# DLRM tower: eight outputs of layers 2 and 3 multiplied and clipped per g on VectorE, added up in PSUM by TensorE

**Trace summary.** The page is one execution under the profiler, slowest core; times in us unless marked ns, Lnnn a source line. Parts: engine busy times, 40 slices in busy tenths (PEclk is TensorE's granted clock), DMA queues, the critical chain, the costliest instruction groups (busy, mean ns, idle before and its releaser), DMA issues.

```text
span 61.0 us, 833 instructions; the slowest of 8 cores (59.0 to 61.0 us)
## 1 busy us (share of the span) xinstructions
PE 44.4 (73%) x299; PEld 17.2 (28%) x299; DVE 41.7 (68%) x61; ACT 25.5 (42%) x75; POOL 39.4 (65%) x39
## 2 busy tenths in 40 slices
PE   0000455628456999999999999999989969994940
PEld 0000141303123214242314433266321522322800
DVE  2000005996999999999999999364999799803040
ACT  5301219662826601753037000001999799905000
POOL 1288768887688879999999997002996599300000
PEclk9999999999999999999999999999999997559999
DMA  0046532434334333058500000000000000000000
GB/s 0 5 124 121 107 116 86 110 105 129 86 86 124 113 107 86 0 92 354 226 1 0 0 0 0 0 11 0 0 5 0 0 5 0 0 0 0 0 0 0
DMA packets 1240, 3.36 MB, mean 55 GB/s; under 512 B 450, under 2 KB 596, under 8 KB 1236
## 3 DMA queue, kind: packets, MB, share of 16 engines
q0 software_dynamic: 768, 2.10, 13.2%
q1 hardware_dynamic: 468, 1.21, 6.2%
HBM read 3.30 MB, written 0.00 MB: 54 GB/s over the span
## 4 chain that ended last, share of the span: by engine, by line
PE 48%; POOL 17%; ACT 14%; DMA 7%; issue 7%; DVE 4%; DVEq 0%; ACTq 0%
PE work_bank L335 28%; POOL X L228 17%; ACT X L266 8%; PE turn_bank L366 6%; DMA X<-in_tbl,ids_sb 4%; ACT XT L266 4%; PE turn_bank L428 3%; PE turn_bank L311 3%; PE turn_bank L352 3%; DMA ids_sb<-in_ids 3%; PE turn_bank L360 1%; PE work_bank L424 1%; PE turn_bank L419 1%; DVE squares L490 1%; DVE XT L206 1%
## 5 line engine op out<-in xcount | busy, mean ns | idle before, releaser
L453 DVE TENSOR_TENSOR vec_pairs<-turn_bank,XT 128x1792 f32<-128x1792 f32 (+8 forms) x17 | 26.9, 1642 | 9.2 <-ACT XT L253 9.2
L228 POOL DMA_INDIRECT X<-in_tbl,ids_sb x16 | 15.4, 963 | 6.8 <-issue 4.6
L311 PE MATMUL turn_bank<-early_sb,X 128*128 128x128 f32 x32 | 9.3, 410 | 12.3 <-DMA X<-in_tbl,ids_sb 12.2
L234 POOL TENSOR_TENSOR pool_pairs<-XT 128x1280 f32<-128x1280 f32 (+3 forms) x5 | 14.5, 2940 | 0.1
L335 PE MATMUL work_bank<-vec_pairs,early_sb 128*32 128x512 f32 (+1 forms) x116 | 13.9, 582 | 0.0
L253 ACT ACTIVATE XT<-turn_bank 128x256 f32<-128x256 f32 x16 | 5.8, 381 | 11.7 <-PE turn_bank L311 11.7
L366 PE MATMUL turn_bank<-filler 128*128 128x512 bf16 x29 | 9.5, 448 | 1.0 <-ACT XT L266 0.4
L311 PEld LDWEIGHTS turn_bank<-early_sb,X 128*128 128x128 f32 x32 | 4.6, 194 | 18.6 <-DMA X<-in_tbl,ids_sb 9.6
L206 POOL TENSOR_TENSOR X<-z,proj_pool 128x256 f32<-128x256 f32 (+1 forms) x6 | 4.4, 769 | 4.6 <-DVE z L470 4.6
L266 ACT ACTIVATE X<-X,late_sb 128x256 f32<-128x256 f32 x10 | 5.0, 496 | 1.2 <-DVE X L206 1.2
L335 PEld LDWEIGHTS work_bank<-vec_pairs,early_sb 128*32 128x32 f32 x116 | 3.7, 116 | 5.7 <-issue 5.6
(11 more groups left out here) (63 smaller groups left out, 33.7 us busy)
## 6 DMA issues: line engine op xcount, KB each, us to landing
late_sb<-in_late SPq DMA_DIRECT2D x1, 978.0 KB
X<-in_tbl,ids_sb POOLq DMA_INDIRECT x16, 2.8
early_sb<-in_early SPq DMA_DIRECT2D x1, 184.5 KB, 2.6
ids_sb<-in_ids SPq DMA_DIRECT2D x1, 8.0 KB, 1.7
b_sb<-in_b SPq DMA_DIRECT2D x1, 1.0 KB
mlp_in<-in_dense_t SPq DMA_DIRECT2D x1, 8.0 KB, 6.0
out_y<-y_row SPq DMA_DIRECT2D x1, 0.5 KB
```

The costliest lines, as they stand in the source:

```text
L228: pool.indirect_dma_start(X[:, f, :], None, tables[f][:, :], bass.IndirectOffsetOnAxis(ap=ids_sb[:, f:f + 1], axis=0)).then_inc(gathered[f ...
L234: pool.tensor_tensor(pool_pairs[:, at:at + n, :], XT[:, k:k + 1, :].to_broadcast([P, n, HB]), XT[:, j:j + n, :], ALU.mult).then_inc(pool_d ...
L311: last = pe.transpose(turn_bank[f % TB][:, P * h:P * h + P], X[:, f, P * h:P * h + P], ident)
L453: vec.tensor_tensor(vec_pairs[:, at:at + n, :], turn_bank[k % TB][:, None, 0:HB].to_broadcast([P, n, HB]), XT[:, j:j + n, :], ALU.mult).th ...
```

**Starting point.**

- median of 3 runs: 63.35 us (63.0 to 63.92)
- profiled execution, its own time: 62.83 us
- its span, slowest core (core 4): 61.0 us
- spans of the eight cores: 59.0 to 61.0 us
- VectorE busy: 41.7 us, 68%
- ScalarE busy: 25.5 us, 42%
- GpSimd busy: 39.4 us, 65%
- TensorE busy (products): 44.4 us, 73%
- granted TensorE clock, core 4, 51 to 54.5 us: 0.53
- the same stretch, each other core: 1.00

**Reference program.**

```python
def layers(x, Ws, bs):            # x: (B, 16, 256)
    xk, outs = x, []
    for i in range(3):
        z = einsum('bfe,bge->bfge', x, xk).reshape(B, 256, 256)
        z = einsum('bcl,oc->bol', swapaxes(z, 1, 2), Ws[i]) + bs[i][None, :, None]
        z = sum(relu(z), axis=-1)                     # (B, 16)
        outs.append(z)
        xk = broadcast_to(z[:, :, None], (B, 16, 256))
    return concatenate(outs, axis=1)

h = concatenate([layers(e, Ws, bs), dense_ctx], axis=1)   # 64 columns
h = maximum(h @ W_top1 + b_top1, 0)                       # 512
h = maximum(h @ W_top2 + b_top2, 0)                       # 256
y = h @ W_top3
```

**Patch.** Outputs 0 to 7 of both layers no longer go through `term_product`. For each g VectorE makes max(z[g] * p[o, f], -bias[o]) for all eight at once (128 elements). TensorE adds these blocks up, two in one product of 256 columns against the identity, into a PSUM region that starts with 8 times the bias. A reduction on VectorE then gives the eight sums. VectorE writes terms of output 8 only, and ScalarE sums outputs 8 to 15. GpSimd writes those of 9 to 15. In layer 3 it writes the part of g = 12 to 15 ahead of the rest. The filler products of this part now stand between the passes.

```diff
-VEC_CHUNKS = [(0, 1), (1, 2), (3, 2), (5, 3)]
-POOL_CHUNKS = [(8, 1), (9, 1), (10, 2), (12, 2), (14, 1), (15, 1)]
-ACT_SUMS = [0, 1, 2, 3, 4, 5, 6, 7, 14, 15]
-VEC_SUMS = [8, 9, 10, 11, 12, 13]
+FOLD = 8
+FW = FOLD * F
+ACT_SUMS = [8, 12, 13, 14, 15, 9, 10, 11]
+VEC_TERM = 8
+POOL_CHUNKS = [(12, 1), (13, 1), (14, 1), (15, 1), (9, 1), (10, 2)]
+POOL_EARLY = (12, 16)
+POOL_OUT = (9, 16)
+G_ORDER = [list(range(F)), [8, 12, 13, 14, 15, 9, 10, 11] + list(range(FOLD))]
+HEAD_START = 2
...
+        clips = [vec_pairs[:, F // 2 * l:F // 2 * l + F // 2, :] for l in range(LAYERS)]
+        z1T_ps = turn_bank[4][0:O, N2:N2 + P]
+        fold_ps = [sum_bank[:, N2:N2 + 2 * FW], zT_ps[:, N2:N2 + 2 * FW]]
...
             for o, n in POOL_CHUNKS:
                 term_product(pool, 0, o, n, proj_pool).then_inc(terms_pool, 1)
+            g, end = POOL_EARLY
+            pool.wait_ge(z_of_act, 1 + max(ACT_SUMS.index(o) for o in range(g, end)))
+            term_product(pool, 1, POOL_OUT[0], POOL_OUT[1] - POOL_OUT[0], proj_pool, g, end).then_inc(terms_pool, 1)
             pool.wait_ge(z_of_act, len(ACT_SUMS))
-            pool.wait_ge(z_of_vec, len(VEC_SUMS))
+            pool.wait_ge(z_of_vec, 1)
             for o, n in POOL_CHUNKS:
-                term_product(pool, 1, o, n, proj_pool).then_inc(terms_pool, 1)
+                term_product(pool, 1, o, n, proj_pool, 0, g).then_inc(terms_pool, 1)
...
+            def fold(l, i):
+                return pe.matmul(fold_ps[l], ident, clips[l][:, i, :], start=False, stop=(i == F // 2 - 1))
...
-            pe.matmul(hidden2_ps, ones[:, :], b2_sb[:, :], start=True, stop=False)
+            for l in range(LAYERS):
+                pe.matmul(fold_ps[l], eights[:, :], rows_sb[:, N2 + 2 * FW * l:N2 + 2 * FW * l + 2 * FW], start=True,
+                          stop=False)
             pe.wait_ge(z1_ready, 1)
-            pe.matmul(zT_ps[0:O, 0:P], z[:, 0:O], ident, start=True, stop=True).then_inc(z_turned, 1)
-            fill(sum_bank, 3)
-            for done in range(1, len(ACT_SUMS)):
-                pe.wait_ge(z_of_act, done)
-                fill(sum_bank, 1 + done % 2)
-            pe.wait_ge(zT_copied, 1)
-            pe.wait_ge(dense_in, 16)
-            for c in range(C1):
-                pe.matmul(hidden1_ps[c], w1_a[:, c, :], mlp_in[:, :], start=True, stop=False)
-            for done in range(len(ACT_SUMS) + 2, 2 * len(ACT_SUMS)):
-                pe.wait_ge(z_of_act, done)
-                fill(sum_bank, 1 + done % 2)
+            pe.matmul(z1T_ps, z[:, 0:O], ident, start=True, stop=True).then_inc(z_turned, 1)
+            pe.matmul(hidden2_ps, ones[:, :], rows_sb[:, 0:N2], start=True, stop=False)
+            for i in range(F // 2):
+                pe.wait_ge(clips_ready, 2 * i + 2)
+                last = fold(0, i)
+                if i < F // 2 - 1:
+                    fill(turn_bank[3], 1)
+            last.then_inc(folded, 1)
+            fill(turn_bank[3], 1)
+            for i in range(F // 2):
+                pe.wait_ge(clips_ready, F + 2 * i + 2)
+                last = fold(1, i)
+                if i in (2, 3):
+                    pe.wait_ge(zT_copied, 1)
+                    pe.wait_ge(dense_in, 16)
+                    for c in (2 * i - 4, 2 * i - 3):
+                        pe.matmul(hidden1_ps[c], w1_a[:, c, :], mlp_in[:, :], start=True, stop=False)
+                elif i < F // 2 - 1:
+                    fill(turn_bank[3] if i < 2 else sum_bank, 1)
+            last.then_inc(folded, 1)
...
+            def clip_terms(l, i):
+                g = G_ORDER[l][i]
+                vec.scalar_tensor_tensor(
+                    clips[l][:, i // 2, FW * (i % 2):FW * (i % 2) + FW].rearrange("p (o f) -> p o f", f=F), proj_turned[:, l, 0:FOLD, :],
+                    z[:, O * l + g:O * l + g + 1], bias_neg[:, l, 0:FOLD, None].to_broadcast([P, FOLD, F]),
+                    ALU.mult, ALU.max).then_inc(clips_ready, 1)
+
+            def sum_folded(l):
+                vec.wait_ge(folded, l + 1)
+                vec.tensor_reduce(z[:, O * (l + 1):O * (l + 1) + FOLD],
+                                  fold_ps[l].rearrange("p (t o f) -> p o t f", t=2, f=F), mybir.AxisListType.XY,
+                                  ALU.add).then_inc(z_of_vec, 1)
...
-            for o, n in VEC_CHUNKS:
-                term_product(vec, 0, o, n, proj_turned).then_inc(terms_vec, 1)
-            vec.wait_ge(bias_ready, 2)
-            for o in VEC_SUMS:
-                sum_term(0, o)
+            term_product(vec, 0, VEC_TERM, 1, proj_turned).then_inc(terms_vec, 1)
+            vec.wait_ge(bias_ready, 1)
+            for i in range(F):
+                clip_terms(0, i)
+            for i in range(HEAD_START):
+                vec.wait_ge(z_of_act, i + 1)
+                clip_terms(1, i)
+            sum_folded(0)
             vec.wait_ge(z_of_act, len(ACT_SUMS))
-            vec.wait_ge(z_of_vec, len(VEC_SUMS))
-            for o, n in VEC_CHUNKS:
-                term_product(vec, 1, o, n, proj_turned).then_inc(terms_vec, 1)
-            for o in VEC_SUMS:
-                sum_term(1, o)
+            vec.wait_ge(z_of_vec, 1)
+            term_product(vec, 1, VEC_TERM, 1, proj_turned).then_inc(terms_vec, 1)
+            for i in range(HEAD_START, F):
+                clip_terms(1, i)
+            sum_folded(1)
```

More of the change, by code:

```diff
@@ L83, in chunk_of, with dlrm_tower @@
     return next(i for i, (first, n) in enumerate(chunks) if first <= o < first + n)
-def dlrm_tower(nc, ids, dense_t, tables, early, late, b2, out):
+def dlrm_tower(nc, ids, dense_t, tables, early, late, rows, out):
     fp32, i32 = mybir.dt.float32, mybir.dt.int32
@@ L105, in dlrm_tower @@
         late_sb = sb("late_sb", [P, l_width])
-        b2_sb = sb("b2_sb", [1, N2])
+        rows_sb = sb("rows_sb", [1, N2 + LAYERS * 2 * FW])
         ones = sb("ones", [1, P])
+        eights = sb("eights", [1, P])
         filler = sb("filler", [P, BANK], mybir.dt.bfloat16)
@@ L123, in dlrm_tower @@
         bias_neg = sb("bias_neg", [P, LAYERS, O])
-        bias_all = sb("bias_all", [P, LAYERS, O])
         mlp_in = sb("mlp_in", [2 * O, P])
@@ L187, in dlrm_tower @@
         z1_ready = sem("z1_ready")
+        clips_ready = sem("clips_ready")
+        folded = sem("folded")
         terms_vec = sem("terms_vec")
@@ L203, in dlrm_tower, with term_product @@
         block = ctx.enter_context(nc.Block())
-        def term_product(engine, l, o, n, of_p):
+        def term_product(engine, l, o, n, of_p, g=0, end=F):
             return engine.tensor_tensor(
-                terms[l][:, o:o + n, :].rearrange("p o (g f) -> p o g f", g=F),
-                z[:, None, O * l:O * l + O, None].to_broadcast([P, n, O, F]),
-                of_p[:, l, o:o + n, None, :].to_broadcast([P, n, O, F]), ALU.mult)
+                terms[l][:, o:o + n, F * g:F * end].rearrange("p o (g f) -> p o g f", f=F),
+                z[:, None, O * l + g:O * l + end, None].to_broadcast([P, n, end - g, F]),
+                of_p[:, l, o:o + n, None, :].to_broadcast([P, n, end - g, F]), ALU.mult)
         @block.sync
@@ L217, in _ @@
             sp.dma_start(late_sb[:, :], late[:, :]).then_inc(late_in, 16)
-            sp.dma_start(b2_sb[:, :], b2[:, :]).then_inc(late_in, 16)
+            sp.dma_start(rows_sb[:, :], rows[:, :]).then_inc(late_in, 16)
             sp.dma_start(mlp_in[O:2 * O, :], dense_t[:, :]).then_inc(dense_in, 16)
@@ L238, in _ @@
             pool.tensor_scalar(bias_neg[:, :, :], bias12, -1.0, None, ALU.mult).then_inc(bias_ready, 1)
-            pool.tensor_scalar(bias_all[:, :, :], bias12, float(FF), None, ALU.mult).then_inc(bias_ready, 1)
             pool.wait_ge(proj_ready, 1)
@@ L261, in sum_terms @@
                 for o in sums:
-                    if o < POOL_CHUNKS[0][0]:
-                        act.wait_ge(terms_vec, len(VEC_CHUNKS) * l + chunk_of(VEC_CHUNKS, o) + 1)
+                    if o == VEC_TERM:
+                        act.wait_ge(terms_vec, l + 1)
                     else:
-                        act.wait_ge(terms_pool, len(POOL_CHUNKS) * l + chunk_of(POOL_CHUNKS, o) + 1)
+                        act.wait_ge(terms_pool, (len(POOL_CHUNKS) + 1) * l + chunk_of(POOL_CHUNKS, o) + 1)
                     act.activation(terms[l][:, o, :], terms[l][:, o, :], ACT.Relu, bias=bias12[:, l, o:o + 1],
@@ L291, in _ @@
             act.wait_ge(z_turned, 1)
-            act.activation(mlp_in[0:O, :], zT_ps[0:O, 0:P], ACT.Copy).then_inc(zT_copied, 1)
+            act.activation(mlp_in[0:O, :], z1T_ps, ACT.Copy).then_inc(zT_copied, 1)
             sum_terms(1, ACT_SUMS)
@@ L398, in _ @@
             pe.wait_ge(late_in, 32)
-            pe.wait_ge(ones_set, 1)
-            pe.matmul(hidden2_ps, ones[:, :], b2_sb[:, :], start=True, stop=False)
+            pe.wait_ge(ones_set, 2)
+            for l in range(LAYERS):
+                pe.matmul(fold_ps[l], eights[:, :], rows_sb[:, N2 + 2 * FW * l:N2 + 2 * FW * l + 2 * FW], start=True,
```

(25 more changed lines are left out.)

**Estimate beforehand.** TensorE's fp32 passes with fillers were taken to bound both layers: +2.4 us at full clock, 1.4 on a core already delayed by fillers, +1.9 expected. That gave 65.2 us, range 62.7 to 66.6.

**Outcome.** The kernel now needs 10.4% more time.

The kernel before took 63.17 us (median of 4 executions, 62.83 to 63.92), the changed one 70.07 us (median of 4, 69.47 to 71.63; a fifth execution on record took 69.16). The ratio is 1.104, with a 95% interval of 1.089 to 1.119: slower by 6.9 us. The ratio is of executions in which neither die was disturbed. The profiled execution of the changed kernel took 70.18 us, with a span of 68.4 us on its slowest core.

A forecast was written before the change was run, and what follows sets the result against it.

The forecast's parts named there:

- TensorE's passes: Both layers: eight fp32 passes per layer at 0.46 us, 0.68 with a filler, outlast VectorE's 0.42 per pass and set the pace.
- The step that failed: TensorE in both layers: passes 0.46 us and fillers 0.22 throughout; the sum held no term for a clock fall.
- TensorE's chain: Layers 2 and 3 together: TensorE's line of passes and fillers makes the end 2.4 us later on a full-clock core.
- taken off the sum: Layer 3's end: a core already delayed by fillers loses only 1.4 us, so +1.9 was expected instead of +2.4.
- Layer 2: From z1: bias products and turn until 43.6, passes 3.7 us, fillers 1.5, sum 0.5; z2 at 49.3, 1.4 us later.
- Layer 3: After z2: term and first pair 0.8 us, passes 3.2, fillers 0.9, hidden-layer products 1.2, sum 0.5; end 55.9 against 53.5.
- The rival of the prediction: Both layers: passes at VectorE's 0.42 us, ScalarE and GpSimd close, 62.2 us; only faster by over 2% was priced, 0.17.
- VectorE's price: VectorE's small operations in both layers: 0.21 us per block, or 0.42 per pass, scaled from its old products.

**Why the prediction was wrong.**

The direction, slower, and the reason given for it, TensorE's passes, were right; the size was not: 70.07 us measured, 65.2 forecast, 66.6 the top of the range. The step that failed was the clock: everything on TensorE was priced at its full rate, and a fall of that clock, which took the 3.3 us that remain of the measured +6.9 once the chain's 3.6 are counted, was put at nothing without a reason. Another 1.2 us of TensorE's chain was missing, and 0.5 us had been taken off the sum because the core read before the change had already lost time to its fillers. Together that is the 5.0 us between +1.9 forecast and +6.9 measured.

**The main cause: TensorE's own chain.** The forecast was that eight fp32 passes of 0.46 us with a filler of 0.22 between them would outlast VectorE's blocks and set the end of both layers. That is what happened: VectorE was done with its blocks and waited for the last pass, 1.9 us in layer 2 and 2.8 us in layer 3 on a core at full clock. A pass measured 0.43 us and a filler 0.22. On cores at full clock the stretch that holds all of the change, from VectorE's copy of z1 (the first layer's sums) to TensorE's turn of z2 and z3 (those of layers 2 and 3), grew from 11.5 to 15.1 us. With the passes alone turned to bf16 (0.11 us each) it was 10.8 us on the core whose clock held. So 3.6 of the 6.9 us are the chain of fp32 passes and what stands between them. Executions in which no core's clock fell agree: 62.5 to 62.6 us for the kernel before, 66.1 to 66.3 us for the changed one with its two bias products replaced by fillers or spread over 128 partitions.

**Mis-sized: +2.4 us was forecast for that chain, +3.6 measured.** Layer 2 missed 0.4 us: the passes were put 1.5 us behind z1's copy and began 2.0 us behind it, since the three bias products and the turn take 1.05, 0.62 and 0.32 us in the chain. Leaving out the two bias products alone shortened the stretch by 0.65 us. Layer 3 missed 0.8 us: the term and the first pair took 1.0 and not 0.8, and the first pass behind z2 and the two that follow hidden-layer products took 0.70, 0.63 and 0.63 us instead of 0.46.

**The step that failed: the clock.** The forecast's sum has no term for a fall, although the trace of the kernel before shows one: 0.53 on its slowest core from 51 to 54.5 us, while fillers ran. In the changed kernel it fell to 0.50 on six of eight cores, and cost them 1.7 us (four cores) or 3.3 us (two cores) in the stretch; the slowest core also lost 1.4 us in the head. That core was slowest for a reason outside the change as well: its ids were loaded 1.1 us late. Since the slowest core is what is timed, the falls went into the median nearly in full: it was 66.79 us with five fillers in place of the two bias products and 67.38 us with bias products on all 128 partitions, both with every core at 1.000 in the profiled execution. Against 70.07 us that is about 3 us for the clock. What brings on this fall is shown too: the products that begin each sum with the bias were one partition deep, and with 128-partition products of the same type, length and number in their place the clock held on all eight cores of the profiled execution, and on 41 of 48 over six of them, against 8 of 40 in the changed kernel. Two limits remain: these two kernels were not run side by side on one chip, and the weights' values changed with the depth. Narrow products are also not the only way to a fall: it came on 28 of 120 cores of the kernel before, and in the head of five cores of the profiled execution with no fold bias at all.

By the Trainium skill, page "TensorE: Matmul & The Clock Gate", section "What's actually happening", a monitor sets the clock by "how busy the PE has been recently". The traces fit that in part in the run with 128-partition bias products and bf16 passes together: TensorE was busy only 5.08 of 6.60 us in layer 3 of core 0, and the clock fell, on seven of eight cores; with fp32 passes and the same bias products it was busy 13.7 of 15.0 us, and the clock held on all. But over layer 3 the one core whose clock held was no busier than core 0 (5.34 against 5.47 of 7.00 us), so the share of busy time does not settle it. They do not agree if busy is read as the busy column of the profile: that column was 1.00 while the clock fell behind the one-partition products. The measurement decides: here the depth of the products counted, not the time occupied.

**The rival of the prediction** was that passes go at VectorE's pace and the time ends at 62.2 us. It was wrong for fp32 passes. It is close for bf16 ones, whose stretch at full clock is 0.7 us shorter than before the change, though no run got that gain into its median, because the clock fell.

**VectorE's price** was off without effect: 0.21 us per block was forecast, 0.26 measured. Two blocks still take 0.53 us, less than a pass with its filler at 0.65.

**What stays open:** why a fall lasted twice as long on two of the six cores, what made the clock fall in layer 3 with bf16 passes, and what made it fall in the head on five cores when the bias products were left out. A clock that holds together with bf16 passes was not tried for.

**What to carry to other kernels.**

An engine that looks free because it only runs fillers is not free once real fp32 products and its fillers stand in one line: add up its own chain (passes, fillers, bias products, pieces woven in) and compare it with the pace of the engine that feeds it. A new product on TensorE should be priced twice, in time and in what it does to the clock, and a core of the old trace whose clock already fell is a reason to give that a term of its own. A bias brought in by a one-partition product is cheap in neither here: 0.65 us of chain for two of them, and about 3 us through the clock; the same sum spread over 128 partitions cost nearly the same chain time (a stretch of 15.0 against 15.1 us) and kept the clock on 41 of 48 cores.

**What was not expected of the hardware.**

- Two fp32 products of 1 partition and 256 columns (four records, 1.1 us) right behind z1's sum were followed by a fall of the granted clock to 0.50 on six of eight cores, with the busy column at 1.00. With 128 partitions the same products gave 1.000 on all eight.
- While the clock was down, dense passes and fillers in an unbroken line (pass 0.85 us, filler 0.43 us, busy 1.00) did not bring it back at once: on core 5 it stood at 0.50 from 43 to 49 us.
- An fp32 pass of 256 columns takes 0.43 us when a filler of full depth stands ahead of it, and 0.63 us behind products of 32 partitions or of one.
- In the kernels at one clock the stretch repeats within 0.01 us over eight cores (15.15 or 15.16, 14.47 or 14.48, 15.02 or 15.03), so one profiled execution resolves a tenth of a microsecond there, where medians of the slowest core scatter by more than 1 us.
